# Reordering the first softmax, the low probabilities and the weight loads of a fused attention and feed-forward kernel

## The diff under test

- ScalarE loads `fsc` ahead of its part of `w_base`, not behind it.
- SyncE no longer issues the weight loads of heads 2 (dense) and 3 to 7; ScalarE does: a QKV load at the end of a step, a dense load behind the key projection.
- The first softmax stands ahead of `weight_scales(1)` on VectorE, and on ScalarE the dense pairs of head 0 move behind it, into step 1.
- `probabilities_low` computes one copy of the low part and copies it to the second place, instead of computing both.
- In the middle steps VectorE takes the QKV maxima of head i + 2 ahead of the dense maxima of head i + 1.
- In step 1 the maxima and scales move behind the attention's evacuations; in the last step ScalarE makes the dense pairs ahead of the softmax.
- Some of the work before the first step changes places on VectorE and TensorE, and the preparation of the folded feed-forward matrix is cut into two halves.

```diff
@@ SyncE
             values_in(0)
-            load_qkv(3)
             group_rows_out(2)
             group_rows_in(2)
-            load_dense(2)
...
                     group_rows_in(i + 2)
-                if i + 3 < KV:
-                    load_qkv(i + 3)
-                if i + 2 < KV:
-                    load_dense(i + 2)
@@ ScalarE
+            act.dma_start(fsc[:, :], ffn_affine.to_broadcast([P, 2])).then_inc(s["fsc_in"], 16)
             act.dma_start(FB[:, 0, :], w_base[:, 0, :]).then_inc(base_in[0], 16)
-            act.dma_start(fsc[:, :], ffn_affine.to_broadcast([P, 2])).then_inc(s["fsc_in"], 16)
...
+            def load_qkv(i):
+                act.wait_ge(*low_of_pair(i - 2, QKV_PAIRS - 1))
+                act.dma_start(WN[i % 2][:, 0:DT, :], weights[i, :, 0:DT, :]).then_inc(wq_in[i % 2], 16)
+            def load_dense(i):
+                act.wait_ge(*low_of_pair(i - 2, PAIRS - 1))
+                act.dma_start(WN[i % 2][:, DT:WT, :], weights[i, :, DT:WT, :]).then_inc(wd_in[i % 2], 16)
...
-            weight_high(0, QKV_PAIRS)
             projected(1, VT)
-            exponentials(0, 0)
-            weight_high(0, QKV_PAIRS + 1)
             probabilities_high(0, 0)
+            load_qkv(3)
             for i in range(1, KV):
                 more = i + 1 < KV
                 if i > 1:
                     projected(i, VT)
                 projected(i, KT)
+                if 1 < i < KV - 1:
+                    load_dense(i + 1)
+                if i == 1:
+                    weight_high(0, QKV_PAIRS)
                 projected(i, QT)
                 transposed(i - 1, 0)
+                if i == 1:
+                    weight_high(0, QKV_PAIRS + 1)
                 projected(i, QT + 1)
                 attended(i - 1, 0)
                 attended(i - 1, 1)
                 transposed(i - 1, 1)
-                if more:
+                if i == 1:
+                    load_dense(2)
+                if more and i > 2:
                     weight_high(i + 1, 0)
                 projected(i, QT + 2)
                 attended(i - 1, 2)
                 attended(i - 1, 3)
-                if more:
+                if i == 2:
+                    weight_high(i + 1, 0)
+                if more and i > 1:
                     weight_high(i + 1, 1)
+                if not more:
+                    weight_high(i, QKV_PAIRS)
                 projected(i, QT + 3)
+                if not more:
+                    weight_high(i, QKV_PAIRS + 1)
+                if i == 1:
+                    weight_high(i + 1, 0)
+                    weight_high(i + 1, 1)
                 if more:
                     weight_high(i + 1, 2)
                 for h in range(parts(i)):
                     exponentials(i, h)
-                weight_high(i, QKV_PAIRS)
+                if more:
+                    weight_high(i, QKV_PAIRS)
                 for h in range(parts(i)):
                     probabilities_high(i, h)
-                weight_high(i, QKV_PAIRS + 1)
-                if i == 5:
-                    folded_high()
+                if more:
+                    weight_high(i, QKV_PAIRS + 1)
+                if i + 3 < KV:
+                    load_qkv(i + 3)
@@ VectorE
             def probabilities_low(i, h=0):
                 which = sequences(i, h)
                 dve.wait_ge(s["pr_hi"], i + h + 1)
-                dve.tensor_tensor(PST[:, which, 1::2, :], PR[:, which, :].unsqueeze(2).to_broadcast([P, count(which), 2, S]),
-                                  PST[:, which, 0::2, :], ALU.subtract).then_inc(s["pr_lo"], 1)
+                chained([dve.tensor_tensor(PST[:, which, 1, :], PR[:, which, :], PST[:, which, 0, :], ALU.subtract)])
+                dve.tensor_copy(PST[:, which, 3, :], PST[:, which, 1, :]).then_inc(s["pr_lo"], 1)
...
                 group_max(2, 1)
-                weight_scales(1)
                 scores(0)
                 projected(1, VT)
-                group_max(2, 2)
                 probabilities(0)
+                weight_scales(1)
                 probabilities_low(0)
...
-                ahead = [(i + 1, k) for k in range(QKV_PAIRS, PAIRS)] if more else []
-                ahead += [(i + 2, k) for k in range(QKV_PAIRS)] if i + 2 < KV else []
+                ahead = [(i + 2, k) for k in range(QKV_PAIRS)] if i + 2 < KV else []
+                ahead += [(i + 1, k) for k in range(QKV_PAIRS, PAIRS)] if more else []
                 projected(i, KT)
-                if i > 1:
+                if i > 2:
                     weight_scales(i + 1)
                 if i > 1:
-                    for pair in ahead[0:1]:
-                        group_max(*pair)
+                    next_max(ahead[0:1])
                 projected(i, QT)
...
                 projected(i, QT + 1)
                 attended(i - 1, 0)
                 attended(i - 1, 1)
-                if i == 1:
+                if i == 2:
                     weight_scales(i + 1)
-                    for pair in ahead[0:2]:
-                        group_max(*pair)
...
                 projected(i, QT + 2)
                 attended(i - 1, 2)
                 attended(i - 1, 3)
+                if i == 1:
+                    weight_scales(i + 1)
```

More of the change, by code:

```diff
@@ L253, in load_dense @@
             def load_dense(i):
-                if i >= 2:
-                    sp.wait_ge(*low_of_pair(i - 2, PAIRS - 1))
                 sp.dma_start(WN[i % 2][:, DT:WT, :], weights[i, :, DT:WT, :]).then_inc(wd_in[i % 2], 16)
@@ L474, in folded_rows, with folded_high @@
                 act.activation(LB[:, :], pT[:, :], ACT.Copy, scale=0.5).then_inc(s["m_copied"], 1)
-            def folded_high():
+            def folded_high(h):
+                part = slice(h * NC // 2, (h + 1) * NC // 2)
                 act.wait_ge(s["f_scaled"], 3)
-                act.activation(MHL[:, 0, :, :], M[:, :, :], ACT.Copy, scale=fsum[:, 13:14]).then_inc(s["m_hi"], 1)
-                act.activation(LAHL[:, 0, :, :], LA[:, :, :], ACT.Copy, scale=fsum[:, 14:15]).then_inc(s["m_hi"], 1)
-                act.activation(BST[:, :], LB[:, :], ACT.Copy, scale=fsum[:, 15:16]).then_inc(s["m_hi"], 1)
+                act.activation(MHL[:, 0, part, :], M[:, part, :], ACT.Copy, scale=fsum[:, 13:14]).then_inc(s["m_hi"], 1)
+                if h == 0:
+                    act.activation(LAHL[:, 0, :, :], LA[:, :, :], ACT.Copy, scale=fsum[:, 14:15]).then_inc(s["m_hi"], 1)
+                else:
+                    act.activation(BST[:, :], LB[:, :], ACT.Copy, scale=fsum[:, 15:16]).then_inc(s["m_hi"], 1)
             act.wait_ge(s["pool_turn"], IDENT_TURN)
@@ L518, in _ @@
             folded_rows()
-            weight_high(0, QKV_PAIRS)
+            exponentials(0, 0)
             projected(1, VT)
-            exponentials(0, 0)
-            weight_high(0, QKV_PAIRS + 1)
             probabilities_high(0, 0)
+            load_qkv(3)
             for i in range(1, KV):
@@ L547, in _ @@
                     exponentials(i, h)
-                weight_high(i, QKV_PAIRS)
+                if more:
+                    weight_high(i, QKV_PAIRS)
                 for h in range(parts(i)):
                     probabilities_high(i, h)
-                weight_high(i, QKV_PAIRS + 1)
-                if i == 5:
-                    folded_high()
+                if more:
+                    weight_high(i, QKV_PAIRS + 1)
+                if i + 3 < KV:
+                    load_qkv(i + 3)
+                if i in (KV - 3, KV - 2):
+                    folded_high(i - KV + 3)
             end = KV - 1
@@ L630, in group_max @@
                 column = 0 if k == 0 else k + 1
-                if j >= 3 and (k == QKV_PAIRS):
+                if j >= 3 and k == (0 if j < KV else QKV_PAIRS):
                     dve.wait_ge(s["group_out"], 16 * (j - 2))
@@ L756, in _ @@
             mixed_low(0)
+            first_low(0)
+            mixed_low(1)
             pair_max(0, 1, turn_in[1][:, 0:1]).then_inc(s["turn_ready"], 1)
-            mixed_low(1)
-            first_low(0)
+            mixed_low(2)
             pair_max(0, 2, turn_in[1][:, 1:2]).then_inc(s["turn_ready"], 1)
-            for n in range(2, NT):
-                mixed_low(n)
+            mixed_low(3)
             dequantize(3)
@@ L772, in _ @@
             first_low(2)
-            pair_max(1, 0, turn_in[2][:, 0:1]).then_inc(s["turn_ready"], 1)
             scores_scales(0)
@@ L832, in folded_part, with next_max, folded_lows @@
                     folded_scales()
[L833 to L838, removed]
+                if i >= KV - 2:
+                    folded_lows(i - KV + 2)
+            def next_max(pairs):
+                for pair in pairs:
+                    if pair is not None:
+                        group_max(*pair)
+            def folded_lows(h):
+                part = slice(h * NC // 2, (h + 1) * NC // 2)
+                dve.wait_ge(s["m_hi"], 2 * h + 2)
```

(57 more changed lines are left out.)

## The computation

```python
c   = einsum('bct,bcd->bdt', x, w_cond[condition])       # a 32x32 mixing matrix for each sequence
qkv = c @ w_qkv.T                                        # 32 query heads, 8 key and value heads, 128 each
scores = where(causal, einsum('bskgd,btkd->bkgst', q, k) / sqrt(128), min)
x   = x + einsum('bkgst,btkd->bskgd', softmax(scores), v).reshape(B, S, 4096) @ w_dense.T
y   = x @ W.T + ((x @ lora_A[labeler]) @ lora_B.T) * 0.5
x   = x + y @ (scale * (qweight - zero_point)).T + bias
```

## The kernel as it stood

| what | before |
|---|---|
| median of 3 runs | 324.6 us |
| lowest and highest of them | 310.67 and 349.5 us |
| profiled execution: time; span of its slowest core | 312.13 us; 310.3 us |
| TensorE busy, idle | 285.0 us (92%), about 25 us |
| VectorE, ScalarE, GpSimd busy | 227.0, 167.2, 94.0 us |
| mean granted TensorE clock, this core (core 7) | 0.979 |
| chain that ended last, by engine | PE 49%, DVE 22%, ACT 14%, DMA 10% |
| low probabilities (`PST`, L720), each of 9 | 2282 ns |
| load of 1536 KB of QKV weights, median from issue to landing | 10.9 us |
| load of 1024 KB of dense weights, the same | 7.4 us |

### Profiler output for the unedited kernel

One profiled execution on the slowest core, in us unless ns is written; L12 is line 12 of the kernel. 1 busy time (PEld: TensorE's weight loads), 2 busy tenths in 40 slices (PEclk: granted clock), 3 DMA queues, 4 the chain that ended last, 5 costly groups with the idle time before them and its releaser, 6 DMA issues.

```text
span 310.3 us, 5215 instructions; the slowest of 8 cores (303.1 to 310.3 us)
## 1 busy us (share of the span) xinstructions
PE 285.0 (92%) x2089; PEld 154.0 (50%) x2089; DVE 227.0 (73%) x381; ACT 167.2 (54%) x218; POOL 94.0 (30%) x60
## 2 busy tenths in 40 slices
PE   5899899769699999999999999999999999699992
PEld 1367346425346555555645565456545655344640
DVE  1369887746987798789749978995957775897523
ACT  1132647634962787276739663968596453831110
POOL 5210008230642074217402550255044400312600
PEclk9999999968999999999999999999999999889998
DMA  4999535849329327612865285212431003000006
GB/s 125 270 330 334 198 116 66 259 65 280 122 38 267 123 68 145 226 60 66 184 207 99 46 246 172 64 27 48 154 69 52 36 0 70 0 2 0 2 0 135
DMA packets 14408, 37.01 MB, mean 119 GB/s; under 512 B 3312, under 2 KB 7856, under 8 KB 12336
## 3 DMA queue, kind: packets, MB, share of 16 engines
q1 hardware_dynamic: 13680, 36.28, 43.1%
q10 hardware_dynamic: 576, 0.33, 0.4%
q0 software_dynamic: 128, 0.07, 0.1%
HBM read 33.50 MB, written 3.17 MB: 118 GB/s over the span
## 4 chain that ended last, share of the span: by engine, by line
PE 49%; DVE 22%; ACT 14%; DMA 10%; issue 2%; POOL 1%; DVEq 0%; ACTq 0%
PE pP L1078 19%; PE pD L1131 10%; PE pD L1136 5%; DMA WN<-weights 5%; ACT WS L425 4%; ACT WN L428 4%; DVE gmax L589 4%; PE pP L1063 3%; DVE QHL L669 3%; DMA gall<-group_rows 2%; DMA fsc<-ffn_affine 2%; DVE PST L720 2%; PE pS L1088 2%; DVE turn_in L589 2%; PE pA L1004 2%
## 5 line engine op out<-in xcount | busy, mean ns | idle before, releaser
L389 POOL TENSOR_TENSOR WS<-WN,WS 128x1024 f16<-128x1024 f32 x37 | 79.7, 2154 | 175.6 <-ACT WN L428 175.6
L1078 PE MATMUL pP<-CHL,WS 128*128 128x512 f16 x480 | 111.6, 385 | 4.9 <-DVE VHL L669 3.1
L1078 PEld LDWEIGHTS pP<-CHL,WS 128*128 128x128 f16 x480 | 46.0, 99 | 57.6 <-issue 10.2
L1131 PE MATMUL pD<-AHL,WS 128*128 128x512 f16 x216 | 51.0, 379 | 1.6 <-ACT AHL L453 1.6
L425 ACT ACTIVATE WS<-WN,wts 128x1024 f16<-128x1024 f32 x40 | 46.0, 1152 | 10.3 <-DVE wts L662 5.8
L589 DVE TENSOR_REDUCE gmax<-WN 128x1 f32<-128x1024 f32 x34 | 40.8, 1211 | 4.7 <-DMA WN<-weights 4.7
L428 ACT ACTIVATE WN<-WN,wts 128x1024 f32<-128x1024 f32 x37 | 42.6, 1151 | 0.0
L443 ACT ACTIVATE QHL<-pP 128x512 f16<-128x512 f32 x32 | 19.2, 601 | 33.5 <-PE pP L1078 33.5
L669 DVE SCALAR_TENSOR_TENSOR QHL<-pP,QHL 128x512 f16<-128x512 f32 x33 | 22.6, 685 | 15.6 <-ACT QHL L443 15.3
L1131 PEld LDWEIGHTS pD<-AHL,WS 128*128 128x128 f16 x216 | 20.5, 98 | 25.9 <-issue 2.5
L1136 PE MATMUL pD<-AHL,WS 128*128 128x512 f16 x108 | 27.7, 379 | 0.3 <-DVE AHL L669 0.3
(11 more groups left out here) (171 smaller groups left out, 302.4 us busy)
## 6 DMA issues: line engine op xcount, KB each, us to landing
WN<-weights SPq DMA_DIRECT2D x7, 1536.0 KB, 10.9
WN<-weights SPq DMA_DIRECT2D x8, 1024.0 KB, 7.4
VST<-value_rows SPq DMA_DIRECT2D x32, 128.0 KB, 2.8
gall<-group_rows SPq DMA_DIRECT2D x8, 384.0 KB, 6.2
value_rows<-VHL SPq DMA_DIRECT2D x8, 256.0 KB, 6.0
WN<-weights SPq DMA_DIRECT2D x3, 512.0 KB, 11.6
FQ<-q_ffn SPq DMA_DIRECT2D x4, 256.0 KB, 8.6
XN<-x_rows SPq DMA_DIRECT2D x2, 512.0 KB, 11.6
```

Of the source, the lines that this page charges most:

```text
L389: pool.tensor_tensor(pair16(i, k, 1), pair32(i, k), pair16(i, k, 0), ALU.subtract).then_inc(low_of_pair(i, k)[0], 1)
L1078: last = mm(pP[t % 2][:, :], WS[i % 2][:, t, w, c, :], CHL[:, h, c, :], start=(c == 0 and w + h == 0), stop=(c == NC - 1 and w == 1))
L1131: mm(pDense(i, c)[:, :], WS[i % 2][:, DT + c, w, g, :], attention(i)[:, 0, g, :], start=(g == 0 and w == 0), stop=False)
```

## On the chip

Slower: a run takes 6.1% more time than it did.

| | kernel before | changed kernel |
|---|---|---|
| median (lowest to highest) | 319.2 us of 4 runs (310.7 to 349.5) | 332.0 us of 4 runs (330.8 to 333.0) |
| ratio after / before | | 1.061, 95% interval 1.037 to 1.085 |
| profiled execution; span of its slowest core | 312.13; 310.3 us | 330.83; 329.0 us |
| mean granted clock of that core | 0.979 | 0.893 |
| TensorE, VectorE busy | 285.0, 227.0 us | 306.2, 220.5 us |

The changed kernel is slower. One number can't be understood without this: in some executions, of either kernel, the granted clock of some cores falls to 0.81 for some 160 us, and here the changed kernel had that in every execution, the kernel before, judged by its times, in two of four. The ratio sets 330.8 and 331.6 us of the changed kernel against 310.7 and 313.9 us of the kernel before; it leaves out the 324.6 and 349.5 us.

What follows compares the result with a forecast made beforehand. TensorE, busy 92% of the span, was taken as the bound, so gains could come only where it stands still. From 310.7 us, less 8, less 3, plus 3, gives 302.7; predicted 302.5 us, range 296.5 to 309.5 us.

Steps and rivals of the forecast that it cites:

- 8 us around the first softmax: Around the first softmax: of 10.9 us of TensorE waits, lowered clock and idle time, 8 us were expected back.
- 3 us in the last step: 254 to 285 us: shorter low-probability work and two weight pairs leaving the softmax give 3 of 3.7 idle us.
- 3 us for later weight loads: QKV weight loads issued later by ScalarE: VectorE waits 0.7 us in each of four steps, booked as 3 us lost.
- strongest way to the other side: Loads keep 10.9 us, VectorE stands 3.4 us in four steps, TensorE follows, its clock falls: 317 us; no separate chance given.
- 10.9 us of waits and lowered clock: Around the first softmax: 1.9 us projection bank, 3.0 us low probabilities, 3.4 us lowered clock, 2.6 us idle TensorE.
- new waits for weights: Around the first softmax: expected to take part of the 10.9 us, so that 8 us come back.

## Looking back

### Why the prediction was wrong

The prediction said 302.5 us: the lowest time of before, 310.7, less 8 us around the first softmax, less 3 us in the last step, plus 3 us for later weight loads. It was 332.0 us (ratio 1.061, 1.037 to 1.085). Two steps failed: the sum had no term for a fall of the granted clock, which made up about 20 us, and of the 8 us around the first softmax nothing came back.

**The main cause.** In most executions of the changed kernel the granted clock of two or more cores falls to 0.81 for some 160 us, which makes such a core some 10 to 25 us longer. In the profiled execution core 2 had a clock of 0.81 from about 93 us to about 252 us, did 642 products in the 97 us from 125 to 222 us where core 0, with the same program and at 1.00, did 788, and ended at 329.0 us against 307.7. The clock fell in 14 of 17 executions of the changed kernel and in 14 of 55 of the kernel before; the time of a chip's 8 cores is that of the slowest, so one pair of cores is enough. The three executions without a fall took 310.1 to 312.3 us, where the kernel before took about 313 beside them: the new order as such costs nothing, but it gains next to nothing either, and even these three lie above the predicted range, which ended at 309.5 us. The prediction's sum had no term for this, nor had its strongest way to the other side (317 us, by waits for weights). The profile before could hardly have given it: its cores lie at 0.97 to 1.00. But its three times, 310.7, 324.6 and 349.5 us, were wide apart, and the prediction took the lowest as its base without asking what the others were; that base was itself about 2 us under the median of executions without a fall (313).

**What brings the falls.** This is known only in part. In the changed kernel TensorE stands still in step 1, ahead of the scores of head 1; in its profiled execution for 7.2, 4.2, 7.4 and 1.5 us on cores 0 to 3. With that gap filled by 30 products that nobody reads, all waits and DMAs left in place, 8 of 24 executions fell; on the one chip where both were run it was 2 of 12 against 4 of 6, which may be chance. With the gap removed by an earlier maximum 3 of 8 fell, where on the same chip the order with the gap fell in 13 of 14. So the shares say that the standstill has a part in it, though neither edit alters it alone. It is not the whole: a standstill of 5.4 to 8.0 us put into the kernel before gave 1 of 6, and the new order around the first softmax in that kernel, with waits of up to 5.0 and 10.1 us, gave 2 of 8. In an execution of the changed kernel in which no core fell, all eight cores had the wait, for 3.5 to 6.8 us. Which other part of the change is needed with it, the weight loads issued by ScalarE, the order of the later steps or another, stays open; the order of the first two small loads was tried from both sides and has no part in it (8 of 8 fell with it put back, 4 of 12 with it alone). Nor does the standstill explain every fall: four cores of the profiled execution fell at about 13 us, long before it, and what set those off stays open too. No execution of the kernel before with a fall was profiled, so where its falls begin is not known.

**"Of which I expect 8 back" around the first softmax.** The prediction counted 10.9 us of waits and lowered clock there and left 2.9 us of them to new waits for weights. The saving was real and was given back at once. The waits for the values' bank and the first low probabilities shrank, but the scores of head 1 reached VectorE at 85.6 us on the slowest core, as before (85.6), and on core 0 even later (85.4 against 82.7). The step that failed is the 2.9 us said to be lost to new waits: it was all of it, and the wait was for gathered maxima, not for weights. The change takes the last maximum of the next group 5 us later, so its round trip through memory (4.1 us out, 9.5 us back) ends at 79.6 us, and VectorE and TensorE wait for it. With that one maximum put back to its old place the scores came at 76.8 us, 8.8 us earlier, and executions without a fall took 306.5 us, a ratio of 0.982 (0.978 to 0.986). Against the kernel before that is 4.9, 6.8 and 7.8 us earlier on cores 0, 2 and 7, so the 8 us were near the upper end of what that stretch could give; 5 to 6 us reached the end (the cores' median went from 309.0 before, and 308.3 with the late maximum, to 303.2 us). The gate was a maximum that the prediction never followed to its reader.

**"3 us more" from the last step.** In core 0 from 254 to 285 us TensorE's busy time went from 27.3 to 29.2 us and its clock from 0.94 to 1.00, about 1.9 + 31 x 0.06 = 3.8 us of work, near the forecast. The low probabilities take 1.08 + 0.29 us in the median instead of 2.31. Yet the cores without a fall are only 0.7 us shorter in the median (309.0 to 308.3 us, on one chip), so most of this was lost elsewhere: on core 0 the scores of head 1 came 2.7 us later, and from 93 to 254 us TensorE was busy 157.9 us instead of 159.0. Whether these two make up the whole loss was not traced.

**"3 us" for later weight loads.** The loads were rightly sized, the wait was not: it came out with the other sign, and small. The prediction had VectorE stand 0.7 us in each of four steps for loads of 7 to 8 us. They land in 7.0 us instead of 10.9 (7.9 on core 0), and from 93 to 285 us VectorE waits 0.8 us for weights ahead of its maxima, where the kernel before waited 4.7. Issuing them later (on core 0 at 152.2 us instead of 144.2 in the step looked at) did no harm.

**The other side.** Its way, VectorE and TensorE following late loads, did not happen; the slowdown came by another one.

### What to carry to other kernels

When work is moved ahead of a round trip through memory, follow the last contribution to that trip to its reader: here one reduction sent the group off at 66.0 instead of 57.1 us and cost 8.8 us at the reader, more than the reorder had won there. When the times of one kernel lie 4 to 12% apart, look at the granted clock by core first, count how often it falls, and compare like with like; a schedule change can alter that share, and with it the median, without altering the schedule's own length. In this kernel closing the standstill of TensorE also went with fewer falls (11 of 32 executions against 14 of 17), even where it was closed with products that nobody reads; that it would help elsewhere is not shown.

### What the runs showed of the hardware

Beside its two levels, 1.2 and 2.4 GHz (0.5 and 1.0 in the rows), TensorE's granted clock has a third, 0.81.
```profile
0.00:13.00 13.00, 9.98 (x23) 3.77 (x24) 3.14 (x11) 1.59 (x2) 5.96 (x13) 0.99 0.80 188
13.00:20.00 7.00, 5.57 (x25) 3.57 (x24) 4.11 (x10) 2.03 (x8) 1.26 (x6) 0.81 1.01 350
...
125.00:170.00 45.00, 45.00 (x313) 24.25 (x311) 27.88 (x43) 21.79 (x28) 13.25 (x7) 0.81 0.44 130
170.00:186.00 16.00, 15.67 (x136) 8.27 (x135) 12.89 (x23) 12.31 (x16) 4.55 (x3) 0.95 0.28 92
186.00:254.00 68.00, 67.48 (x533) 36.98 (x532) 54.98 (x93) 46.68 (x57) 25.74 (x13) 1.00 0.33 96
```

The Trainium skill, page "TensorE: Matmul & The Clock Gate", section "Seeing it yourself", describes a peak-current limiter that takes a whole die to 13/16 of the clock once a third core on it runs dense matmuls, "and holds it while the load lasts". The level agrees, 0.81; the rest does not agree with the traces here. All eight cores ran dense products at mean clocks of 0.96 and more in most executions of the kernel before, pairs of cores fell, sometimes both pairs of a die, sometimes one alone, and a fall ended, at 174 us, while TensorE was busy 15.7 of 16 us and then 67.5 of 68. By the page every execution would have run at 0.81 nearly throughout, and the shares above could not differ.
